# A two-layer transformer block: how the two expert stages open and close

**Profiler page.** The page is one execution under the profiler, slowest core; times in us unless marked ns, Lnnn a source line. Parts: engine busy times, 40 slices in busy tenths (PEclk is TensorE's granted clock), DMA queues, the critical chain, the costliest instruction groups (busy, mean ns, idle before and its releaser), DMA issues. The chain is left out here.

```text
span 2255.8 us, 37840 instructions
## 1 busy us (share of the span) xinstructions
PE 2103.5 (93%) x14745; PEld 1629.7 (72%) x14745; DVE 1416.8 (63%) x2410; ACT 1358.3 (60%) x2596; POOL 294.3 (13%) x268
## 2 busy tenths in 40 slices
PE   6999999999988978899999979999999999967898
PEld 4788787788864546688888847777887878755676
DVE  5555555455554864599999954455554455577787
ACT  3666566566653433488888835665665666543675
POOL 1212112121110000100000201211111121102001
PEclk9999999999998988899999989999999999988999
DMA  4001000010103002699999920101010010013896
GB/s 159 20 20 39 20 33 25 20 38 20 39 20 147 22 16 97 242 370 374 360 365 361 349 89 20 38 20 38 20 38 20 20 39 20 20 57 126 322 361 249
DMA packets 53905, 262.35 MB, mean 116 GB/s; under 512 B 9560, under 2 KB 9944, under 8 KB 27104
## 3 DMA queue, kind: packets, MB, share of 16 engines
q1 hardware_dynamic: 47424, 244.71, 29.1%
q0 software_dynamic: 2560, 8.39, 1.1%
q10 hardware_dynamic: 3744, 6.82, 0.8%
HBM read 243.91 MB, written 15.99 MB: 115 GB/s over the span
## 5 line engine op out<-in xcount | busy, mean ns | idle before, releaser
L591 DVE COPY c_pt<-bank 128x512 f32<-128x512 f32 x256 | 177.1, 692 | 554.7 <-PE bank L406 554.7
L791 ACT ACTIVATE c_pr<-wide,c_nmax 128x512 f32<-128x512 f32 x512 | 349.3, 697 | 147.6 <-DVE c_nmax L583 76.1
L273 POOL TENSOR_TENSOR c_clo<-land,c_chi 128x512 fp32r<-128x512 f32 x120 | 154.6, 1291 | 1003.8 <-ACT c_chi L760 909.2
L406 PE MATMUL bank<-ident,c_pr 128*128 128x128 f32 x2048 | 267.8, 274 | 3.0 <-DVE c_pt L591 2.0
L406 PEld LDWEIGHTS bank<-ident,c_pr 128*128 128x128 f32 x2048 | 240.4, 141 | 37.3 <-DVE c_pt L591 2.9
L774 ACT ACTIVATE c_khi<-bank,c_cols 128x512 fp32r<-128x512 f32 x128 | 88.1, 688 | 251.8 <-PE bank L94 251.8
L92 PE MATMUL bank<-c_wv_hi,c_chi 128*128 128x512 f32 x512 | 216.7, 423 | 21.1 <-DVE c_clo L522 19.7
L92 PE MATMUL bank<-c_chi,c_wk_hi 128*128 128x512 f32 x512 | 214.0, 418 | 0.3 <-DVE c_wk_lo L514 0.2
L94 PE MATMUL bank<-c_wv_hi,c_clo 128*128 128x512 f32 x512 | 203.7, 398 | 0.0
L94 PE MATMUL bank<-c_chi,c_wk_lo 128*128 128x512 f32 x512 | 201.9, 394 | 0.0
L93 PE MATMUL bank<-c_wv_lo,c_chi 128*128 128x512 f32 x512 | 201.8, 394 | 0.0
(11 more groups left out here) (389 smaller groups left out, 4230.9 us busy)
## 6 DMA issues: line engine op xcount, KB each, us to landing
moe_hr<-in_L_ffn_w SPq DMA_DIRECT2D x68, 1024.0 KB, 7.6
land<-in_L_ffn_w SPq DMA_DIRECT2D x34, 1024.0 KB, 7.7
land<-in_ctx SPq DMA_DIRECT2D x31, 1024.0 KB, 4.9
moe_raw<-in_L_ffn_w SPq DMA_DIRECT2D x18, 1024.0 KB, 7.8
moe_raw<-in_L_ffn_we_gate SPq DMA_DIRECT2D x8, 1024.0 KB, 6.6
land<-in_L_ffn_we_up SPq DMA_DIRECT2D x8, 1024.0 KB, 6.2
moe_raw<-in_L_ffn_we_down SPq DMA_DIRECT2D x8, 1024.0 KB, 6.1
moe_raw<-in_L_ffn_we_up SPq DMA_DIRECT2D x7, 1024.0 KB, 5.5
```

Of the source, the lines that this page charges most:

```text
L273: nc.gpsimd.tensor_tensor(clo[:, g % 2, c, :], raw[:, c, :], f32(chi[:, g % 2, c, :]), ALU.subtract) \
L406: last = pe.transpose(TB[n % 2][:, h * P:(h + 1) * P], pr[:, u % 2, h, n * P:(n + 1) * P], k["ident"][:])
L591: nc.vector.tensor_copy(pt[:, n, :], TB[0][:]).then_inc(pt_dve, 1)
L791: nc.scalar.activation(pr[:, u % 2, h, :], S[h][:], ACT.Exp, bias=nmax[:, b % 2, i, at:at + 1], scale=-1.0 if masked else 1.0, accum_out=d ...
```

**Timings so far.**

| what | value |
|---|---|
| time, median of 3 runs | 2254.37 us (2252.17 to 2254.64) |
| profiled execution: its own time / its span | 2257.59 us / 2255.8 us |
| mean granted TensorE clock | 0.97 |
| PE busy | 2103.5 us (93%) |
| DVE busy | 1416.8 us (63%) |
| ACT busy | 1358.3 us (60%) |
| HBM read | 243.91 MB |

**Task.**

```python
# layer 0: experts with a hidden width of 2048 and a two-step router
logits = silu(x @ rw1 + rb1) @ rw2 + rb2
k_logits, k_index = top_k(logits, 2);  k_prob = softmax(k_logits)
for e in range(8):
    we = sum(where(k_index == e, k_prob, 0.0), axis=-1)
    out = out + we[:, None] * (silu(x @ w1[e] + b1[e]) @ w2[e] + b2[e])
# layer 1: gated experts with a hidden width of 512
logits = x @ router_w + router_b
# the same two best experts and softmax; every token's rows are sorted by expert, then
ff = (silu(rows @ we_gate[e]) * (rows @ we_up[e])) @ we_down[e]
out[token] += prob * ff
x = x + out          # x was normalised before each stage; the plain x is added
```

**Modification.** Layer 1's second tile is no longer read back from the table: ScalarE makes a 0/1 matrix from distances between slots (Abs, then Relu of one minus it), VectorE adds its two halves, and TensorE gathers the tile by a product (`place_next`). ScalarE makes layer 1's share matrices of the last two tiles in the same way, where VectorE made them before. The rows, copies and subtractions of the second tile move ahead of other weights' in ScalarE's and VectorE's order. In both layers the last but one tile, in layer 0 with the bias, is joined ahead of the last contraction, and waits for the transposed rows and for the first 0/1 matrices are cut into single blocks. In layer 0 VectorE adds the gathered rows before the end of the loop, and ScalarE measures the first two blocks of rows for the next normalisation.

```diff
...
+def measure_on_scalar(nc, act, k, x, b, spare, summed, squared):
+
+    after(act, squared, b)
+    nc.scalar.activation(spare, x[:, b, :], ACT.Identity, scale=-float(D) ** -1.5, accum_out=k["low_mean"][:, b:b + 1]).then_inc(summed, 1)
+    act.wait_ge(summed, b + 1)
+    nc.scalar.activation(spare, x[:, b, :], ACT.Square, bias=k["low_mean"][:, b:b + 1], scale=float(D) ** -0.5,
+                         accum_out=k["row_var"][:, b:b + 1]).then_inc(squared, 1)
+
+
+def finish_rows(nc, dve, k, squared, n, twice=False):
+
+    dve.wait_ge(squared, n)
+    nc.vector.tensor_scalar(k["mv"][:, 0:n, 0], k["low_mean"][:, 0:n], -float(D) ** 0.5, None, ALU.mult)
+    nc.vector.tensor_scalar_add(k["ve"][:, 0, 0:n], k["row_var"][:, 0:n], LN_EPS)
+    if twice:
+        nc.vector.tensor_scalar(k["ve"][:, 1, 0:n], k["row_var"][:, 0:n], 1.0 + LN_EPS, LN_EPS * LN_EPS, ALU.mult, ALU.add)
...
+        next_1st, next_2nd = rows_in[:, 6, :], rows_in[:, 7, :]
+        here_next = xT[:, 1, :].rearrange("p (b t) -> p b t", b=NB)
...
+        low_slot, low_next, low_prob = (m.sb(n, [P, NB, 2]) for n in ("low_slot", "low_next", "low_prob"))
...
-        CHUNK = ((1, 3), (3, 7), (7, 11), (11, NT))
+        CHUNK = ((1, 3), (3, 7), (7, 11), (11, NT)) if first else ((2, 4), (4, 7), (7, 11), (11, NT))
...
+        JB = (ps[0], ps[1], ps[6], ps[7])
...
+                        if j == 0:
+                            pe.wait_ge(s_["xT"], c + 1)
...
+                        if not first:
+                            pe.wait_ge(s_["xT"], q + 1)
...
-                pe.wait_ge(s_["xT"], C)
...
                 def place_first():
-                    pe.wait_ge(s_["here"], NB)
-                    for c in range(C):
-                        for b in range(NB):
+                    for b in range(NB):
+                        pe.wait_ge(s_["here"], b + 1)
+                        for c in range(C):
                             last = pe.matmul(XB[:, c * P:(c + 1) * P], xn[:, b, c * P:(c + 1) * P], here[:, b, :],
-                                             start=(b == 0), stop=(b == NB - 1))
+                                             start=(b == 0 and c == 0), stop=(b == NB - 1), skip_group_check=True)
+                    last.then_inc(x_turned, 1)
+
+                def place_next():
+                    pe.wait_ge(xlo_done, 1)
+                    pe.wait_ge(s_["next"], 1)
+                    for b in range(NB):
+                        for c in range(C):
+                            last = pe.matmul(XB[:, c * P:(c + 1) * P], xn[:, b, c * P:(c + 1) * P], here_next[:, b, :],
+                                             start=(b == 0 and c == 0), stop=(b == NB - 1), skip_group_check=True)
                     last.then_inc(x_turned, 1)
...
-                def join_late():
-                    pe.wait_ge(s_["late_kept"], LATE)
-                    if first:
-                        pe.wait_ge(s_["b_in"], 32)
-                        pe.wait_ge(s_["weT"], 1)
+                def join_late(l):
+                    pe.wait_ge(out_kept, EARLY + l + 1)
+                    if l == 0:
+                        pe.wait_ge(s_["late_kept"], LATE)
+                        pe.wait_ge(xlo_done, NT)
+                        if first:
+                            pe.wait_ge(s_["b_in"], 32)
+                            pe.wait_ge(s_["weT"], 1)
                     for b in range(NB):
-                        if first:
-                            pe.matmul(ps[b][:], weT[:, b * P:(b + 1) * P], b2[:], start=True, stop=False)
-                        for l in range(LATE):
-                            if b == 0:
-                                pe.wait_ge(out_kept, EARLY + l + 1)
-                            last = pe.matmul(ps[b][:], late_T[:, l, b * P:(b + 1) * P], ob[:, (EARLY + l) % 2, :],
-                                             start=(l == 0 and not first), stop=(l == LATE - 1))
-                        last.then_inc(s_["y_made"], 1)
+                        if first and l == 0:
+                            pe.matmul(JB[b][:], weT[:, b * P:(b + 1) * P], b2[:], start=True, stop=False)
+                        last = pe.matmul(JB[b][:], late_T[:, l, b * P:(b + 1) * P], ob[:, (EARLY + l) % 2, :],
+                                         start=(l == 0 and not first), stop=(l == LATE - 1))
+                        if l == LATE - 1:
+                            last.then_inc(s_["y_made"], 1)
...
+                        if g == NG + 1:
+                            join_late(0)
                         if g >= 2:
                             contract(g - 2)
...
                         if g == 0:
+                            place_next()
                             for l in range(LATE):
                                 turn_late(l)
-                            turn_x(1)
+                        if g == NG:
+                            join_late(0)
                         if g >= 1:
                             contract(g - 1)
-                join_late()
+                join_late(LATE - 1)
...
+                def near_next():
+                    act.wait_ge(s_["low_slots"], 1)
+                    for i, to in enumerate((next_1st, next_2nd)):
+                        for b in range(NB):
+                            nc.scalar.activation(to[:, b * P:(b + 1) * P], in_tile[:], ACT.Abs, bias=low_next[:, b, i:i + 1]).then_inc(s_["apart"], 1)
+                    act.wait_ge(s_["apart"], 2 * NB)
+                    for to in (next_1st, next_2nd):
+                        nc.scalar.activation(to, to, ACT.Relu, bias=k["ones"][:, 0:1], scale=-1.0).then_inc(s_["near"], 1)
+
+                def late_distances():
+                    for b in range(NB):
+                        for i, to in enumerate((late_of, late_2nd)):
+                            nc.scalar.activation(to[:, :, b * P:(b + 1) * P], in_late[:], ACT.Abs, bias=low_slot[:, b, i:i + 1]) \
+                                .then_inc(s_["late_apart"], 1)
+
+                def late_shares():
+                    act.wait_ge(s_["late_apart"], 2 * NB)
+                    act.wait_ge(s_["low_prob"], 1)
+                    for b in range(NB):
+                        for i, to in enumerate((late_of, late_2nd)):
+                            nc.scalar.activation(to[:, :, b * P:(b + 1) * P], to[:, :, b * P:(b + 1) * P], ACT.Relu,
+                                                 bias=prob[:, b, i:i + 1], scale=low_prob[:, b, i:i + 1]).then_inc(s_["late_near"], 1)
+
+                if not first:
+                    near_next()
+                    late_distances()
                 high_x(0)
+                if not first:
+                    late_shares()
...
+                    for b in range(2):
+                        act.wait_ge(s_["out"], b + 1)
+                        measure_on_scalar(nc, act, k, x, b, xn[:, 2, :], s_["summed"], s_["squared"])
                     root_table(nc, k)
...
                             high(0, g + 1)
                         if 1 <= g < NT - 1:
                             high_x(g + 1)
+                        if g == 0:
+                            high_x(1)
                         if g + 1 < NG:
                             high(1, g + 1)
                         if g < NG:
                             high(2, g)
-                        if g == 0:
-                            high_x(1)
...
-                for b in range(NB):
-                    s.mark(nc.vector.tensor_scalar(here[:, b, :], in_tile[:], slot_f[:, b, 0:1], None, ALU.is_equal))
-                s.wait()
-                for b in range(NB):
-                    nc.vector.scalar_tensor_tensor(out=here[:, b, :], in0=in_tile[:], scalar=slot_f[:, b, 1:2], in1=here[:, b, :],
-                                                   op0=ALU.is_equal, op1=ALU.add).then_inc(s_["here"], 1)
+                if not first:
+                    s.mark(nc.vector.tensor_scalar(low_next[:], slot_f[:], -1.0, float(P), ALU.mult, ALU.add))
+                    nc.vector.tensor_scalar(low_slot[:], slot_f[:], -1.0, None, ALU.mult).then_inc(s_["low_slots"], 1)
+
+                for two in ((0, 1), (2, 3)):
+                    for b in two:
+                        s.mark(nc.vector.tensor_scalar(here[:, b, :], in_tile[:], slot_f[:, b, 0:1], None, ALU.is_equal))
+                    s.wait()
+                    for b in two:
+                        nc.vector.scalar_tensor_tensor(out=here[:, b, :], in0=in_tile[:], scalar=slot_f[:, b, 1:2], in1=here[:, b, :],
+                                                       op0=ALU.is_equal, op1=ALU.add).then_inc(s_["here"], 1)
...
+                    nc.vector.tensor_scalar(low_prob[:], prob[:], -1.0, None, ALU.mult).then_inc(s_["low_prob"], 1)
                     low(0, 0)
+                    dve.wait_ge(s_["near"], 2)
+                    nc.vector.tensor_tensor(xT[:, 1, :], next_1st, next_2nd, ALU.add).then_inc(s_["next"], 1)
                     low_x(0)
                     low(1, 0)
```

(25 more changed lines are left out.)

**Predicted.** It took the expert stages' openings and ends, where TensorE waits for VectorE, as what can be won: 5.5 + 0.8 + 1.5 + 4.5, about 12 us, less 1 for DMA, giving 2243 us, between 2237 and 2250.

**Effect.** Change in run time: -0.27%.

The change made the kernel faster by 0.27%: 2250.08 us against 2255.84 us (medians of 20 runs each), a ratio of 0.9973 with a 95% interval of 0.9966 to 0.998. That is 5.8 us where 11 were predicted. Single executions of one kernel spread over some 10 us here, and the longer ones show a lower mean granted clock, so the lengths of the two stages in the traces say more than one whole time.

The account below looks back on a forecast made before the run.

Parts of the forecast that it names:

- layer 1's opening: Layer 1's experts: the second tile's first product, at 2098.22 after 5.17 us idling, starts near 2092, 5.5 us won.
- the 12 us of the sum: Both expert stages: 5.5, 0.8, 1.5 and 4.5 us of gains, given as 12 us before 1 is taken off.
- 4.5 for its end: Layer 0's end: early join fills 2.35 us of TensorE idling, VectorE sheds adding and two measurements; 4.5 us won.
- 1.5 for its opening: Layer 0's opening: cutting the waits for transposed rows and 0/1 matrices gives about 1.5 us.
- 5.5 us won: Layer 1's opening: two matrix groups leave VectorE, the tile's low part precedes both weight subtractions; second tile 5.5 us sooner.
- 0.8 for the finer waits: Layer 1: cutting the waits for transposed rows and 0/1 matrices gives about 0.8 us.
- less 1 for the DMA: Layer 1's middle, 361 GB/s against at most 374: an earlier start may partly wait for weights, 1 us off.
- the gathers still close the kernel, so the early join gives nothing: Layer 1's end: gathers still come last there, so joining early wins nothing.
- What the sum counted for VectorE: Layer 0's end: 1.53 us of adding per block and two of four measurements leave VectorE, within the 4.5 us.
- The way to end slower: ScalarE's matrices delay first tile and weight copies 5 us, DMA returns nothing, layer 0's adding stalls VectorE: 2260 us; slower 0.05.

**Why the prediction was right about layer 1's opening and too high in all.**

The main cause of the win is layer 1's opening, as predicted. VectorE no longer makes the share matrices, the second tile comes by a product, and its low part goes ahead of two weight subtractions of 2.3 us each. Its first product starts 34.8 us after the stage's first load instead of 41.5, and the stage takes 192.2 us instead of 199.1. With layer 1's part alone the stage took 190.3 us and layer 0's stayed where it was, and the whole kernel was 3.4 us faster than before (0.5 to 6.1, from the interval). With the order of the second tile's copies alone the stage took 196.1 us, with everything but that order 196.2: neither suffices, and the two together give more than their sum.

The step that failed is layer 0. Of the 12 us of the sum 6 were counted there, 4.5 for its end and 1.5 for its opening; its stage became 2.3 us shorter, and with layer 0's part alone no gain could be seen in the whole time (a ratio of 1.0002). Both stages together won 9.2 us in the profiles where 11 were predicted, and the whole time 5.8.

Point by point:

- Layer 1, "5.5 us won" and 0.8 for the finer waits, less 1 for the DMA: 5.3 predicted, 6.9 in the stage. (A start near 2092 would by itself have been 6.2 us won; it was 2091.62.) That the total came so near is partly luck, for two terms were missing. The second tile's products now run at full clock, where before they began at 0.58 after 5.17 us of idling, so the third tile starts 8.6 us sooner, not 6.7. The DMA took back about 1 us, as predicted: from the third tile's start on, steps longer than the regular 9.44 us cost 5.3 us before and 6.3 after (the sum of what each step between two tiles' starts took beyond it), and ScalarE waited there 10.1 us for weights to land before and 13.8 after. In the profile of layer 1's part alone they cost 4.5, which is most of why that stage was shorter. And the end took back 0.9.
- Layer 1's end, "the gathers still close the kernel, so the early join gives nothing": it cost something. From the last tile's first product to the end it took 27.7 us before and 28.6 after; three other profiles with layer 1's old end have 26.3 to 26.4, and three more with the new one 28.6 to 28.9. Of the four with the old end a late gather closed only one, the kernel before; the others ended as after the change, with the last contraction, its join and VectorE's sums. After, VectorE waits 5.72 us for the second half of the join (the kernel before first, then after):

```profile
2250.24 1.54 DVE L1912 SCALAR_TENSOR_TENSOR rows<-moe_big,moe_kept_prob,rows 128x512 f32<-128x512 f32 x2 [1.35 <-DMA moe_big<-slot_outputs,moe_back_i]
...
2238.46 0.69 DVE L2062 TENSOR_TENSOR rows<-rows,wide 128x512 f32<-128x512 f32 x1 [5.72 <-PE wide L1614]
```

  Its first sum of output and rows comes 18.0 us after the last tile's first product, where it came after 15.8. The 3.9 us of early joining make the last contraction start 1.9 us later. Put back behind it the join does no better (28.9), because there all four blocks' first halves stand ahead of the first block's second. Both halves block by block, as before the change, was not tried with the new opening.
- Layer 0's opening, "1.5 us": wrong. Its gather of the first tile ended at 935.06 us of the span, 69.3 after the stage's first load instead of 74.4. But VectorE, in layer 0, still made the share matrices ahead of the tile's low part:

```profile
935.09 0.59 ACT L1718 CAST moe_xThi<-bank 128x512 fp32r<-128x512 f32 x1 [10.38 <-PE bank L1577]
...
936.17 2.24 DVE L1993 TENSOR_SCALAR moe_big<-moe_in_late,moe_slot_f,moe_prob 128x128 f32<-128x128 f32 x8
...
939.05 0.68 DVE L1975 TENSOR_TENSOR moe_xTlo<-bank,moe_xThi 128x512 fp32r<-128x512 f32 x1
...
939.88 0.77 PE L92 MATMUL wide<-moe_whi,moe_xThi 128*128 128x512 f32 x1
```

  This is the kernel after: the high part is there at 935.68, the low part starts at 939.05. TensorE, short of work meanwhile, ran the first products at a granted clock of 0.50, where before it had 1.00 (columns: window, its length, then busy us and count of PE, PEld, DVE, ACT and POOL, granted clock, DMA share, GB/s):

```profile
939.80:943.00 3.20, 3.16 (x8) 2.48 (x8) 2.13 (x1) 0.00 (x0) 0.18 (x1) 0.50 0.24 91
```

  The first expansion still started 2.0 us sooner, counted from the stage's first load; the first contraction only 0.5 (87.2 against 87.7). Of the 5.1 us, VectorE's order took 3.1 and the slower first products 1.5. Moving the low part ahead of the matrices was not tried.
- Layer 0's end, "4.5 us": mis-sized. From the end of the last but one contraction to the next stage's first load it was 23.2 us before and is 20.2 after, so 3.0. All of it is TensorE's: up to its last joining product it took 18.8 us before and 15.7 after. The early join filled the idling of 2.35 us before the last contraction, and that contraction took 3.3 us at a clock of 1.00 where it had taken 4.6 mostly at a lower one (kernel before, same columns):

```profile
1303.00:1307.40 4.40, 4.40 (x13) 3.21 (x12) 0.00 (x0) 0.00 (x0) 0.00 (x0) 0.61 0.00 0
```

  What the sum counted for VectorE, the adding and two measurements taken off it, brought nothing: from TensorE's last joining product to the next load it was 4.4 us before and is 4.5 after. One block was measured behind the last output before; now two are (kernel before, then after):

```profile
1320.39 0.69 DVE L1980 TENSOR_TENSOR rows<-rows,wide 128x512 f32<-128x512 f32 x1
1321.11 0.69 DVE L109 BATCH_NORM_STATS2 row_stats<-rows 128x6 f32<-128x512 f32 x1
...
1321.44 0.69 DVE L2062 TENSOR_TENSOR rows<-rows,bank 128x512 f32<-128x512 f32 x1 [0.17 <-PE bank L1614]
1322.04 0.69 DVE L109 BATCH_NORM_STATS2 row_stats<-rows 128x6 f32<-128x512 f32 x1
...
1323.05 0.68 DVE L109 BATCH_NORM_STATS2 row_stats<-rows 128x6 f32<-128x512 f32 x1
```

  About 1 us was lost just ahead of this end: the adding that moved into the loop (1.53 us a block) stands before the low part that the last but one contraction waits for, which starts 1.0 us later in relation to the contraction before it (4.2 us against 3.2). The sum had the adding taken off VectorE's end and nowhere put back. With the early join alone undone the stage took 463.2 us, 0.7 more than before the change: only the join carries layer 0's end.
- The untouched stages were taken as equal; in the pair of profiles they are 2.5 us longer. In eight profiles they range from 1591.7 to 1596.7 us: 1591.7 to 1594.3 in the three kernels built on the old code, 1593.0 to 1596.7 in the five built on the new. The stretch up to layer 0's experts, where the change touches nothing, took 858.7 to 861.3 us in the three and 861.5 to 865.8 in the five; the one between the two expert stages took 731.9 to 733.0 and 731.0 to 731.9. Two tensors that shift all later ones, put alone into the kernel before, changed the time by 0.06% (-0.04 to 0.15). The two stages win 9.2 us in the traces and the median only 5.8: 2.5 of the difference lie in the untouched stages of this pair, and 1.0 in where the two profiled executions stand in their own spread (2257.59 us against a median of 2255.84, and 2250.80 against 2250.08). Whether the new code costs a part of that 2.5 or the executions merely differ stays open.
- The way to end slower, ScalarE holding up the first tile by 5 us: the first tile started 1.4 us sooner. Of its four groups of small operations three, 7.1 us, ran mostly under the gather and one, 4.0 us, behind the high part (2.45, 1.34 and 3.29 us, then 4.04). The Trainium skill's page "ScalarE: Activation LUTs", section "Table sets: the hidden batching unit", lists relu and abs in the set loaded for exp. The trace agrees: between the table load for Exp at 2067.84 and that for Silu at 2083.97 there is none.

The kernel's time before was also 1.5 us longer over 20 runs than over the three that the prediction started from.

**What to carry to other kernels.**

An operation taken off a busy in-order engine is worth what stands directly behind it on the path; so look at what the engine does next, and put that first. Layer 1's opening, where the tile's low part was moved ahead, gained 6.7 us; layer 0's, where it was left behind other work, kept 0.5 of the 5.1 us by which its first gather ended sooner. Look also at the products behind a wait: in layer 1's opening TensorE ran the second tile at full clock after 0.62 us of idling, and began it at 0.50 to 0.67 after 1.49 to 5.17 us (before, and with either half of the change), where the way to the third tile took 1.5 to 2.2 us longer. Work that fills an idle stretch must not bring other work with it that delays what the stretch waits for: in layer 0 the early join paid 3.1 us and the adding moved beside it cost about 1. And ask what the next engine waits for: at layer 1's end, where VectorE closes the kernel with 2.2 us a block, splitting the join brought it its first input 2.2 us later.

**What the hardware showed that was not expected.**

TensorE's granted clock fell from 1.00 to 0.50 while the records show it busy without a gap (8.00 of 8.00 us), during the float32 joining products of layer 0: 2.07 us a pair instead of 1.12, and layer 0's stage took 465.9 us instead of 460.1. The products began at 1300.69 us of the span at the full clock and slowed near 1304. It happened in one of the three profiled executions with the early join in layer 0: not with the whole change, nor with layer 0's part alone, but with the whole change less the order of layer 1's second tile, which acts long after. These are the two levels, 2.4 and 1.2 GHz. The Trainium skill's page "TensorE: Matmul & The Clock Gate", section "What's actually happening", says that the gate follows how busy the engine has been recently. By the records alone the engine was busy here, so this run doesn't show what the gate saw.
